# Attention in blocks of two key tiles, first tiles turned on TensorE, projections spread over the blocks, Wo's transposes later

### What does this kernel compute?

```python
x = x + layernorm(attn(layernorm(x)))      # x: 8192 x 2048, fp32
x = x + layernorm(ffn(layernorm(x)))

def attn(h):                               # 32 heads of 64
    q, k, v = h @ Wq.T, h @ Wk.T, h @ Wv.T # rope on q and k
    # heads 0..29: queries in blocks of 1024, keys from 512 before the block
    # heads 30, 31: all keys; causal mask in both
    return softmax(q @ k.T / 8) @ v @ Wo.T + bo

def quantise(w):
    return clip(round(w / (mean(abs(w)) + 1e-8)), -1, 1)

def ffn(h):                                # hidden size 5632
    return (sigmoid(h @ quantise(w1).T) * (h @ quantise(w2).T)) @ quantise(w3).T
```

### What does the change do?

- **Blocks of two.** TensorE issues the scores of two steps, then a share of the projections, then the values and denominators of the two steps of the block before. Runs are counted in blocks, and from pair 1 on the global run precedes the local ones. A block's projections come from one list, spread almost evenly up to the sixth block of pair 14.
- **First tiles.** The twelve tiles are turned by TensorE into pSA and pSB and copied into XA by ScalarE; the first two loads precede the constants, and the rope tables have a semaphore of their own. Five groups instead of eight come before attention.
- **Weight sums.** The 14 sums of w2 tiles that were done in attention move into the first half of the up-projection.
- **Output projection.** The transposes of tile tc - 2 stand behind the first quarter of tile tc; eight tiles of Wo go to the place of the global keys, and one pass over X4 on ScalarE is left out, its shift being taken up in the last stage.
- **Down-projection.** The first w3 units are quantised a little earlier.

The plan, with the share of projections of each block:

```diff
+    points = [(0.0, 0.0)] + [(base[p] + 2.2, 10.0 * p + 6.0) for p in range(1, 14)]
+    points.append((base[14] + 6.0, float(len(rest))))
+
+    def made(b):
+        for (b0, g0), (b1, g1) in zip(points, points[1:]):
+            if b <= b1:
+                return g0 + (g1 - g0) * (b - b0) / (b1 - b0)
+        return float(len(rest))
+
+    cum = [round(16 * made(b)) for b in range(nblock + 1)]
+    share = [(cum[b], cum[b + 1]) for b in range(nblock)]
+    done = {}
+    for i, g in enumerate(rest):
+        b = [b for b in range(nblock) if cum[b] < 16 * (i + 1) <= cum[b + 1]][0]
+        done.setdefault(b, []).append(g)
```

TensorE:

```diff
-            def values(s):
-                n, p, kt = s.n, s.p, s.kt
-                if s.i == 0 and s.run:
...
+                    n, p, kt = s.n, s.p, s.kt
+                    if s.i == 0 and s.run:
+                        t.wait_ge(*v_nrm.at(s.run - 1))
...
+                    t.wait_ge(*(v_msk.at(n) if s.masked else a_exp.at(n)))
+                    w = VG(kt) if p == 15 else VL(p, kt)
+                    for h in range(2):
+                        t.matmul(pAV[h * 64:h * 64 + 64, s.o:512], w[:, h * 64:h * 64 + 64],
                                  EX(n)[:, h * 512 + s.o:h * 512 + 512],
                                  start=(s.i == 0), stop=s.last, tile_position=(0, h * 64))
...
+                    for h in range(2):
+                        i = t.matmul(pDN[h * 64:h * 64 + 64, s.o:512], ONB[:, 0:64],
+                                     EX(n)[:, h * 512 + s.o:h * 512 + 512],
+                                     start=(s.i == 0), stop=s.last, tile_position=(0, h * 64))
+                i.then_inc(*t_av.up(n // 2))
...
+            for tt in range(12):
+                t.wait_ge(*v_ln.at(("xlt", "l", tt)))
+                if tt >= 2:
+                    t.wait_ge(*a_tr.at(("l", tt - 2)))
+                for k in range(16):
+                    i = t.transpose(pS16[tt % 2][:, k * 128:(k + 1) * 128],
+                                    PXLT[tt % 2][:, k * 128:(k + 1) * 128], IDE[:])
+                i.then_inc(*t_tr.up(("l", tt)))
+                if tt == 5:
+                    t.wait_ge(*a_tr.at(("l", 3)))
+                    for g in BEFORE[:2]:
+                        for dc in range(NDC):
+                            product(g, dc)
+                if tt >= 9:
+                    t.wait_ge(*a_tr.at(("l", 7)))
+                    for dc in range(NDC):
+                        product(BEFORE[tt - 7], dc)
+            for b in range(NBLOCK):
+                if b == 0:
+                    t.wait_ge(*a_tr.at(("l", 11)))
+                for n in (2 * b, 2 * b + 1):
                     scores(STEPS[n])
-                    if n >= LAG:
-                        values(STEPS[n - LAG])
-                    for k in range(*SHARE[n]):
-                        product(SLOT[p][k // 16], k % 16)
-            for n in range(NSTEP - LAG, NSTEP):
-                values(STEPS[n])
+                for k in range(*SHARE[b]):
+                    product(REST[k // 16], k % 16)
...
-                    transposes2(tc - 1)
+                    if hs == 0 and tc >= 2:
+                        if tc == 2:
+                            t.wait_ge(*a_gam.at(0))
+                        transposes2(tc - 2)
```

VectorE and ScalarE:

```diff
+            for tt in range(13):
+                if tt < 12:
+                    v.wait_ge(*l_p[tt % 4].at(tt))
+                    stat(pstage[tt % 4], tt % 2, ("l", tt))
+                if tt:
+                    if tt >= 3:
+                        v.wait_ge(*t_tr.at(("l", tt - 3)))
+                    norm(pstage[(tt - 1) % 4], (tt - 1) % 2, PXLT[(tt - 1) % 2], ("l", tt - 1))
+                if tt in (7, 11, 12):
+                    rope(BEFORE[{7: 1, 11: 2, 12: 3}[tt]])
+            for b in range(NITER):
+                if 0 < b <= NBLOCK:
+                    for s in STEPS[2 * b - 2:2 * b]:
+                        if s.masked:
+                            mask(s)
+                for r, p, qc in ended(b):
+                    leave(r, p, qc)
+                for r, p, qc in ended(b - 2):
+                    if r == LASTG.get(qc):
+                        v.wait_ge(*a_den.at(("g", qc)))
+                        v.tensor_tensor(attn(15, qc), GAO(qc), REC, ALU.mult).then_inc(
...
+            def turn_local(tt):
+                a.wait_ge(*t_tr.at(("l", tt)))
+                a.activation(xa3[:, :, tt * 128:(tt + 1) * 128],
+                             pS16[tt % 2].rearrange("p (d t) -> p d t", d=16),
+                             AF.Copy).then_inc(*a_tr.up(("l", tt)))
...
-                        if before is not None:
-                            a.wait_ge(*v_nrm.at(before))
+                        if used is not None:
+                            a.wait_ge(*v_nrm.at(used))
                         inverse(pDN[:], r)
-                        before = r
-                for g in DONE.get(n - 1, []):
+                        used = r
+                if b < NBLOCK:
+                    for s in STEPS[2 * b:2 * b + 2]:
+                        n = s.n
+                        a.wait_ge(*t_sc.at(n))
+                        if b >= 2 and n % 2 == 0:
+                            a.wait_ge(*t_av.at(b - 2))
+                        a.activation(EX3(n)[:, :, s.o:512], pS3[n % 2][:, :, s.o:512], AF.Exp,
+                                     bias=(bg_c if s.p == 15 else bl_c)(s.qc, s.kt),
+                                     scale=0.125).then_inc(*a_exp.up(n))
+                if b == 0:
+                    value(BEFORE[4])
+                for g in DONE.get(b, []):
```

Weight sums, loads of Wo and first loads:

```diff
-                lo, hi = [min(NFC, NABS2 + (30 * x + 33) // 34) for x in (k, k + 1)]
+                lo, hi = [min(NFC, (44 * x + 34) // 35) for x in (k, k + 1)]
...
+                if h.kind == "vg" and h.p == NBLK - 1:
+                    g.wait_ge(*t_prj.at(h))
+                    for i in range(4):
+                        g.dma_start(wo_t(i), d_wo.ap()[i, :, :]).then_inc(*l_wo.up(None, 16))
+            g.wait_ge(*t_prj.at(REST[-1]))
+            for i in range(4, 8):
+                g.dma_start(wo_t(i), d_wo.ap()[i, :, :]).then_inc(*l_wo.up(None, 16))
+            g.wait_ge(*t_av.at(RUNS[LASTG[1]][2]))
+            for i in range(8, 16):
                 g.dma_start(wo_t(i), d_wo.ap()[i, :, :]).then_inc(
-                    *l_wo.up("all" if i == 11 else None, 16))
+                    *l_wo.up("all" if i == 15 else None, 16))
...
-            y.dma_start(pstage[0], d_xhal.ap()[0:128, :]).then_inc(*l_p[0].up(0, 16))
+            pload(0)
+            pload(1)
             for dst, src in ((BIA[:, 0:24], d_bl.ap()), (BIA[:, 24:152], d_bg.ap()),
-                             (IDE[:], d_id.ap()), (TRI[:], d_msk.ap()),
-                             (CL(0, 1536), d_cl.ap()), (SL(0, 1536), d_sl.ap())):
+                             (IDE[:], d_id.ap()), (TRI[:], d_msk.ap())):
                 y.dma_start(dst, src).then_inc(*l_c.up("all", 16))
-            for tt in range(1, 4):
-                pload(tt)
-            for tt in range(12):
+            pload(2)
+            pload(3)
+            for dst, src in ((CL(0, 1536), d_cl.ap()), (SL(0, 1536), d_sl.ap())):
+                y.dma_start(dst, src).then_inc(*l_cl.up("all", 16))
```

More of the change, by code:

```diff
@@ L52, in add_run @@
                               r, i, i == len(kts) - 1))
-        runs.append((p, qc, len(steps) - 1))
+        runs.append((p, qc, len(steps) // 2 - 1))
     for p in range(NPAIR):
-        base.append(len(steps))
-        add_run(p, 0, range(8))
+        base.append(len(steps) // 2)
         if p == 0:
+            add_run(p, 0, range(8))
             add_run(15, 0, range(4))
-        elif p == 1:
-            add_run(15, 1, range(12))
-        else:
-            add_run(15, p % 2, range(4 * p, 4 * p + 8))
@@ L64, in plan @@
-        if p == 14:
-            add_run(15, 1, range(60, 64))
-        add_run(p, 1, range(12))
[L67 to L109, removed]
+        else:
+            if p == 1:
+                add_run(15, 1, range(12))
+            else:
+                add_run(15, p % 2, range(4 * p, 4 * p + 8))
+            if p == 14:
+                add_run(15, 1, range(60, 64))
+            add_run(p, 0, range(8))
@@ new lines, in plan @@
+        add_run(p, 1, range(12))
+    nblock = len(steps) // 2
+    names = [("v", 0, 0), ("k", 0, 0), ("q", 0, 0), ("k", 0, 1), ("v", 0, 1)]
+    nbefore = len(names)
+    names += [("q", 15, 0), ("kg", -2, 0), ("vg", -2, 0), ("q", 0, 1), ("k", 0, 2),
+              ("v", 0, 2), ("q", 15, 1), ("kg", -1, 0), ("vg", -1, 0),
+              ("kg", 0, 0), ("vg", 0, 0)]
+    for p in range(1, NPAIR):
+        names += [("q", p, 0), ("k", p, 0), ("v", p, 0), ("k", p, 1), ("v", p, 1),
+                  ("q", p, 1), ("k", p, 2), ("v", p, 2)]
+        if p < NBLK:
+            names += [("kg", p, 0), ("vg", p, 0)]
@@ new lines, in plan @@
+    groups = [Group(k, p, part, i) for i, (k, p, part) in enumerate(names)]
```

(215 more changed lines are left out.)

87 lines of the change are left out of this document (21 added, 66 removed).

### What does the profiler show before the change?

One profiled execution on the slowest core, in us unless ns is written; L12 is line 12 of the kernel. 1 busy time (PEld: TensorE's weight loads), 2 busy tenths in 40 slices (PEclk: granted clock), 3 DMA queues, 4 the chain that ended last, 5 costly groups with the idle time before them and its releaser, 6 DMA issues.

```text
span 2169.0 us, 29041 instructions; the slowest of 8 cores (2151.5 to 2169.0 us)
## 1 busy us (share of the span) xinstructions
PE 1983.1 (91%) x9878; PEld 786.5 (36%) x9878; DVE 1315.4 (61%) x1808; ACT 654.6 (30%) x884; POOL 50.3 (2%) x96
## 2 busy tenths in 40 slices
PE   0578899999999999999688899999999999899998
PEld 0222233333333333333134444444444444344443
DVE  3565667776777777774335555553688885344646
ACT  0023455555555555555434421111100000000000
POOL 0000000000000000000100000000000000000000
PEclk9889899999999999999799999999999999999999
DMA  9865779888888888885834498777589994447726
GB/s 211 229 154 142 194 181 214 203 208 209 210 210 227 204 220 213 220 201 139 176 118 175 154 334 284 286 284 268 211 308 319 325 315 157 169 138 250 260 72 212
DMA packets 259102, 466.47 MB, mean 215 GB/s; under 512 B 182672, under 2 KB 182928, under 8 KB 218896
## 3 DMA queue, kind: packets, MB, share of 16 engines
q1 hardware_dynamic: 248400, 427.38, 63.8%
q0 software_dynamic: 10560, 37.23, 9.5%
HBM read 437.69 MB, written 16.78 MB: 210 GB/s over the span
## 4 chain that ended last, share of the span: by engine, by line
PE 77%; DVE 7%; DMA 6%; ACT 4%; issue 3%; SPq 3%; DVEq 0%; ACTq 0%
PE pG L461 11%; PE pT L461 11%; PE pSA L581 7%; PE pSB L581 7%; PE pAV L498 5%; PE pAV L581 4%; PE pT L581 4%; PE pG L581 4%; PE pDN L581 4%; PE pDN L502 3%; DMA AUX<-w_t 3%; PE pSA L601 3%; PE pSB L601 3%; PE pSA L481 3%; PE pSB L481 2%
## 5 line engine op out<-in xcount | busy, mean ns | idle before, releaser
L461 PE MATMUL pG<-XA,WQS 128*128 128x512 bf16 x1008 | 268.3, 396 | 81.2 <-DMA XA<-AB 78.5
L934 ACT ACTIVATE MID<-pSA,BIA 128x1024 bf16<-128x1024 f32 x212 | 222.6, 1050 | 208.6 <-PE pSA L481 208.3
L934 ACT ACTIVATE MID<-pSB,BIA 128x1024 bf16<-128x1024 f32 (+1 forms) x212 | 208.9, 985 | 216.9 <-PE pSB L481 215.8
L461 PE MATMUL pT<-XA,WQS 128*128 128x512 bf16 x944 | 241.9, 383 | 0.0
L461 PEld LDWEIGHTS pG<-XA,WQS 128*128 128x128 bf16 x1008 | 87.9, 100 | 240.3 <-issue 166.8
L662 DVE TENSOR_REDUCE AS<-XA 128x1 f32<-128x2048 f32 x74 | 168.2, 2279 | 0.0
L581 PE MATMUL pSA<-MID,WQS 128*128 128x512 bf16 x736 | 165.1, 383 | 2.1 <-DVE SM L760 2.1
L502 PE MATMUL pDN<-MID,ONB 128*64 128x512 bf16 (+2 forms) x848 | 155.9, 363 | 0.0
L581 PE MATMUL pSB<-MID,WQS 128*128 128x512 bf16 x672 | 148.6, 379 | 0.0
L741 DVE TENSOR_SCALAR WQS<-AUX 128x2048 bf16<-128x2048 int16 x99 | 68.7, 694 | 130.6 <-PE pSA L581 33.2
L498 PE MATMUL pAV<-MID 128*64 128x512 bf16 (+1 forms) x600 | 113.6, 374 | 29.0 <-DVE AB L681 12.4
(11 more groups left out here) (224 smaller groups left out, 2629.9 us busy)
## 6 DMA issues: line engine op xcount, KB each, us to landing
XA<-w_t SPq DMA_DIRECT2D x137, 1024.0 KB, 9.6
XS<-w_t SPq DMA_DIRECT2D x76, 1024.0 KB, 7.2
AUX<-w_t SPq DMA_DIRECT2D x51, 1024.0 KB, 6.6
XS<-x_glob SPq DMA_DIRECT2D x28, 1024.0 KB, 7.1
AUX<-x_glob SPq DMA_DIRECT2D x28, 1024.0 KB, 6.3
WQS<-wk_t POOLq DMA_DIRECT2D x16, 512.0 KB, 8.2
AB<-x_glob SPq DMA_DIRECT2D x8, 1024.0 KB, 4.9
r<-AB SPq DMA_DIRECT2D x8, 1024.0 KB, 3.9
```

The lines of the kernel that those rows point to most:

```text
L461: i = t.matmul(pF[g.index % 2], w[:, dc * 128:(dc + 1) * 128], x, start=(dc == 0), stop=(dc == NDC - 1))
L934: a.activation(EX3(n)[:, :, s.o:512], pS3[n % 2][:, :, s.o:512], AF.Exp, bias=(bg_c if s.p == 15 else bl_c)(s.qc, s.kt), scale=0.125).then ...
```

### How fast was the old version?

| What | us |
| --- | --- |
| median of 3 runs (lowest, highest) | 2177.02 (2172.89, 2319.21) |
| the profiled execution, its own time | 2170.66 |
| its span, slowest core (fastest core) | 2169.0 (2151.5) |
| TensorE busy | 1983.1 (91%) |
| VectorE busy | 1315.4 (61%) |
| ScalarE busy | 654.6 (30%) |
| DMA: bytes moved, mean rate | 466.47 MB, 215 GB/s |

### What happened to the run time?

New time over old: 1.0089, so slower.

The changed kernel takes 2193.93 us (median of 4 runs, 2188.2 to 2197.3) where the kernel before takes 2174.95 us: a ratio of 1.0089, 95% interval 1.0058 to 1.0120. It is 0.9% slower. In its profiled execution the slowest core has a span of 2186.7 us, and the cores lie far apart, 2117.8 to 2186.7 us against 2151.5 to 2169.0 before.

What follows compares the result with a forecast made beforehand. The prediction took TensorE to set the end. Gains of 50 (attention), 27 (start), 22 (before the output projection), 10 (output projection) and 3 us (feed-forward) sum to 112 us, giving 2065 us, with 2000 to 2115 expected.

Steps and rivals of the forecast that it cites:

- turnovers: In attention, switches between kinds of matmul cost 0.33 us a step; two steps per block halve them, saving 70 us.
- new waits: In attention, waits for exponentials, paired masks and DMA queues take back some of the 70 us, leaving 50 us.
- The start: Before attention, tables behind the tiles and transposes on TensorE let attention start near 85 us; 27 us gained.
- The tail: From last projections to output projection, 67 us become 45 with most weight sums gone from there; 22 us gained.
- The output projection: This stage holds some 17 us of gaps, of which later transposes return 10 us.
- the feed-forward stage: Gains at most 3 us net, as 14 weight sums move in and its first half nears the DMA's limit.
- The other side: In attention, doubled blocks make TensorE wait 0.5 us a step, eating 212 us against 132 gained; about 2255 us; slower: 0.04.

### Why was the prediction wrong?

The prediction was 2065 us, with 2000 to 2115 as its range; measured were 2193.93.

**The step that failed** is the one that gave attention 70 us for fewer turnovers and took 20 off "to new waits", naming masks, exponentials and "the DMA queues" in one breath. Attention did not gain 50 us, it lost 56 (965.2 to 1021.6), or some 46 without the projections moved in from the start. The pace was right, as shown below; the waits were mis-sized: TensorE waited 119.7 us against 37.5 before, and behind the waits its clock was 0.90 to 0.92 from 450 to 900 us, where it had been 1.00. That new waits would come, by way of the DMA queues too, the prediction said; which they would be, and that they would outweigh the gain, it did not.

**The main cause** of the measured outcome is a collision of transfers. In each pair four tiles of global keys are turned by DMA transposes, and TensorE projects them when the fourth has landed. Spreading the projections by blocks made the last projections with a pair's old weights end just as VectorE hands over the fourth tile of global keys. The loads of new weights thus started, the first 1.3 to 3.9 us ahead of that tile's DMA transpose and the second during it, and it took 10.6 to 21.1 us instead of 4.2 to 7.2 (pairs 3 to 12); TensorE stood 73.8 us in 12 waits for it. With these loads alone held back until the tile had landed, all else as changed, the wait fell to 12.6 us and the kernel took 2117.3 and 2125.7 us: some 72 us back, and 2.5% faster than before (2121.5, the mean of the two, over the 2176.9 measured beside it is 0.975). The cores of the changed kernel itself say the same: ordered by span, from 2117.8 to 2186.7 us, they are ordered by these waits too, from 35.5 to 73.8 us between 150 and 1040 us.

The Trainium skill, DMA: Bandwidth & Descriptors, section Issuing engines are not separate DMA queues, says that transfers started by different engines end up on the same 16 DMA engines and interleave. The trace agrees: the transposes came from SyncE, the weights from GpSimd, and one held up the other. In the median of ten pairs the tile took 14.9 us where it had taken 5.0; why three times as long no run here shows.

**The second cause** is the loads of w1 tiles, which VectorE sums during attention and which the change put into blocks 4 to 8 of a pair, right behind those transposes in the same queue. VectorE works in order, so a sum whose tile has not come (74 us of such waits from 450 to 900 us for one buffer, 27.8 before) holds up masks and ropes. With those loads left out as well the kernel took 2060.64 us, some 60 us less than with the weights held back alone. Left out alone, with the weights as changed, they gave about as much, 68 us (2125.51), and TensorE's waits for masks, 30.8 us after the change, were gone, but the turned tile was as late as ever (8.3 to 22.7 us). By size the two causes are thus about equal; the collision is called the main one because holding the weights back takes nothing out of the kernel. What leaving out the w1 loads gives (one run each) is a bound on their cost and not a gain to be had, since the 44 tiles must be read somewhere. Which order of them would cost least was not tried.

**The turnovers**, forecast to cost 0.33 us a step and half of that with two steps in a block, were priced rightly. In the run with both collisions removed (weights held back, w1 loads left out) a block without waits went like this on TensorE (timeline: start, busy us, instructions):

```profile
402.04 0.39 PE L474 MATMUL pSA<-MID 64*128 64x512 bf16 x2
...
402.57 1.68 PE L454 MATMUL pG<-XA,WQS 128*128 128x512 bf16 x7
404.10 1.24 PE L454 MATMUL pT<-XA,WQS 128*128 128x512 bf16 x5
...
406.25 0.39 PE L474 MATMUL pSA<-MID 64*128 64x512 bf16 x2
```

4.21 us for 12 projections, two pairs of scores and four pairs of values, 18 x 0.216 = 3.89 us at full pace: 0.32 us lost in a block, where a step, half as much, lost 0.33. In that run attention took 888.1 us with 10 us of projections moved in, some 87 less than before, where 70 were forecast from the turnovers; but it also had fewer waits than before (27.2 us against 37.5) and no loads of w1 tiles beside it, so the 87 are not the turnovers alone. The Trainium skill, TensorEngine Tiling (Array Packing), section Key Properties, says that changing the tiling mode drains TensorE; the trace agrees, with about 0.11 us for each of the three changes.

**The start** was nearly right: scores were forecast from about 85 us, and came at 89.1 (122.5 before). **The tail** was mis-sized: the forecast took 67 us between last projections and output projection from a row of the chain at 1029.68 us that was not the last; the last began at 1040.8, so it was 55 us. After the change it is 46 (1082.9 to 1128.7), as forecast (45), so 9 us were gained there and not 22. (Part of it lies within attention, whose last values come behind the last projections.) **The output projection** gained 6.6 us of 10, **the feed-forward stage** 8.5 where at most 3 were forecast: the sums of w2 tiles moved into it fitted, at 333 GB/s from 1400 to 1500 us against 280 before.

**The other side**, in which blocks of two make TensorE wait at every mask and exponential and the time is 2255 us, had the right sign by the wrong mechanism: with weights held back and w1 loads left out, the blocks as changed, the waits for masks were 0.3 us and those for exponentials under 8.

### What carries over to other kernels?

When the order of compute changes, list what each transfer's start hangs on: a load that waits for the last use of its buffer moves with that use, and may collide with a transpose that another engine needs at once. A short wait per round can cost more than its length: here, behind 4 to 5 us without a matmul, the clock stood at 0.50, and with the weights held back TensorE waited 45 us less in all and the kernel took 72 us less. And where an in-order engine does filler work on loaded tiles, a late load holds up what stands behind the filler, here the masks; starting the load earlier is the obvious remedy, which was not tried.

### What did the runs show of the hardware that was not expected?

A DMA transpose of one tile of 128x2048 in bf16 took 4.2 to 7.2 us beside plain loads of w1 tiles, and 10.6 to 21.1 us when loads of fp32 weights, converted to bf16 by GpSimd's queue, started just before it and during it. Without any load of w1 tiles beside them it still took 8.3 to 22.7 us. Plain loads of w1 tiles (1 MB) that followed such a tile were slow too, 14 to 22 us in the chain of waits from 450 us on where 7.9 was the median of that buffer; with the weights held back the loads of w1 tiles into that buffer, in the same stretch of the chain, took 7.6 to 13.9.

The same program lost different amounts on different cores: 35.5 us of waits for turned tiles between 150 and 1040 us on the core with a span of 2117.8 us and 73.8 on that with 2186.7. With the weights held back the eight cores lay within 2096.9 and 2124.1 us.
